# First projection tile over both column halves per weight slice, and the adjacency work one tile later

## What was changed

The first tile runs its two column halves together, slice by slice, as the weights arrive; x of tile 1 is loaded in the middle of the weights and is split behind them. The first loads of adj wait for weight slice 6 in place of slice 4. The first two degree passes move behind the copies of tile 1, all later passes and turned groups move by one tile (within a tile, pass 0 of a pair now stands behind the middle of an even tile, pass 1 at the head of an odd one), and a table, `turned`, says which groups go in the middle and at the end of a tile; over the last four tiles the groups are spread three at a time, and both passes of the last pair are in tile 30. Each odd degree pass waits on the even one of its pair.

```diff
--- before.py
+++ after.py
@@ -68,6 +68,17 @@
 DMA = 16
 
 
+def turned(t):
+
+    if t < 2:
+        return [], []
+    if t < NT - 4:
+        return ([2 * t - 4, 2 * t - 3], []) if t > 2 else ([], [0, 1])
+    last = 4 * (NT // 2)
+    return [(range(last - 12, last - 9), [last - 9]), ([], [last - 8, last - 7]),
+            ([last - 6, last - 5], []), (range(last - 4, last - 1), [last - 1])][t - (NT - 4)]
+
+
 def build(nc, x, adj, w_seq, a1, a2, w_out, b_out, out):
     seq_d = nc.dram_tensor("seq_d", (N, D), F32).ap()
     hid_d = nc.dram_tensor("hid_d", (2, N, D), F16).ap()
@@ -225,8 +236,9 @@
         def _(sp):
             sp.dma_start(xin[:, 0, :], x_t[0, :, :]).then_inc(x_loaded[0], DMA)
             for k in range(KT):
+                if k == KT // 2:
+                    sp.dma_start(xin[:, 1, :], x_t[1, :, :]).then_inc(x_loaded[1], DMA)
                 sp.dma_start(w_raw[:, k, :], w_seq[k * P:(k + 1) * P, :]).then_inc(w_loaded[k], DMA)
-            sp.dma_start(xin[:, 1, :], x_t[1, :, :]).then_inc(x_loaded[1], DMA)
             sp.dma_start(a_row[:, 0, :], a1.partition_broadcast(P)).then_inc(s.a_loaded, DMA)
             sp.dma_start(a_row[:, 1, :], a2.partition_broadcast(P)).then_inc(s.a_loaded, DMA)
 
@@ -347,7 +359,7 @@
                     pool.dma_start(adj_in[:, (r + 1) % 2, :], adj_t[r + 1, 0, :, :])\
                         .then_inc(adj_loaded[(r + 1) % 2], DMA)
 
-            pool.wait_ge(w_loaded[KT // 2], DMA)
+            pool.wait_ge(w_loaded[KT - 2], DMA)
             pool.dma_start(adj_in[:, 0, :], adj_t[0, 0, :, :]).then_inc(adj_loaded[0], DMA)
             pool.dma_start(adj_odd[:, :], adj_t[0, 1, :, :]).then_inc(s.odd_loaded, DMA)
             pool.wait_ge(w_loaded[KT - 1], DMA)
@@ -434,6 +446,7 @@
                     rows = adj_in[:, r % 2, :]
                 else:
                     act.wait_ge(s.odd_loaded, (r + 1) * DMA)
+                    act.wait_ge(s.degree_made, 2 * r + 1)
                     rows = adj_odd[:, :]
                 nc.scalar.activation(packed(r)[:, :, e], rows, ACT.Copy,
                                      accum_out=degree[:, r % 2, e:e + 1]).then_inc(s.degree_made, 1)
@@ -460,32 +473,35 @@
 
             def project_tile(t):
                 r, u = t // 2, t % 2
-                first, back = (2, r - 1) if u == 0 else (0, r)
-                if u == 0 and t > 0:
+                if t == NT - 2:
+                    degrees(r, 0)
+                elif u == 1 and 1 < t < NT - 1:
                     degrees(r, 1)
-                if t == 0:
+                seq_copy(t, u, 0)
+                if 0 < t < NT - 1:
+                    x_high(t + 1, 1 - u)
+                mid, end = turned(t)
+                for n in mid:
+                    adj_copy(n // 4, n % 4)
+                if t == NT - 2:
+                    degrees(r, 1)
+                elif u == 0 and t > 0:
+                    degrees(r, 0)
+                seq_copy(t, u, 1)
+                if t == 1:
                     degrees(0, 0)
-                seq_copy(t, u, 0)
-                if t + 1 < NT:
-                    x_high(t + 1, 1 - u)
-                if back >= 0:
-                    adj_copy(back, first)
-                    adj_copy(back, first + 1)
-                if t == 0:
                     degrees(0, 1)
-                if u == 1 and t + 1 < NT:
-                    degrees(r + 1, 0)
-                seq_copy(t, u, 1)
+                for n in end:
+                    adj_copy(n // 4, n % 4)
 
             x_high(0, 0)
             for k in range(KT):
                 act.wait_ge(w_loaded[k], DMA)
                 nc.scalar.activation(w_hi[:, k, :], w_raw[:, k, :], ACT.Copy, scale=W_SCALE)\
                     .then_inc(s.w_hi_made, 1)
+            x_high(1, 1)
             for t in range(NT):
                 project_tile(t)
-            for g in range(2, 4):
-                adj_copy(NT // 2 - 1, g)
 
             act.wait_ge(s.s1T_written, 1)
             for n in range(2):
@@ -606,13 +622,15 @@
                     .then_inc(s.seq_reduced, 1)
 
             def project_tile(t):
-                if t % 2 == 0 and t > 0:
+                if t == 2:
+                    fix_adj(0)
+                elif t % 2 == 1 and 1 < t < NT - 1:
                     fix_adj(t // 2)
                 scores(t, 0)
-                if t + 1 < NT:
+                if 0 < t < NT - 1:
                     x_low(t + 1, (t + 1) % 2)
-                if t == 0:
-                    fix_adj(0)
+                if t == NT - 2:
+                    fix_adj(t // 2)
                 scores(t, 1)
 
             x_low(0, 0)
@@ -621,6 +639,7 @@
                 nc.vector.scalar_tensor_tensor(out=w_lo[:, k, :], in0=w_raw[:, k, :], scalar=W_SCALE,
                                                in1=w_hi[:, k, :], op0=ALU.mult, op1=ALU.subtract)\
                     .then_inc(s.w_split, 1)
+            x_low(1, 1)
             dve.wait_ge(s.a_loaded, 2 * DMA)
             for t in range(NT):
                 project_tile(t)
@@ -893,12 +912,10 @@
 
 
 
-            def project(bank, lhs_hi, lhs_lo, r_hi, r_lo, n, arriving=False, into=proj_ps):
+            def project(bank, lhs_hi, lhs_lo, r_hi, r_lo, n, into=proj_ps):
                 cs = slice(n * HALF, (n + 1) * HALF)
                 for k in range(KT):
                     hi, lo = lhs_hi[:, k * P:(k + 1) * P], lhs_lo[:, k * P:(k + 1) * P]
-                    if arriving:
-                        pe.wait_ge(s.w_split, k + 1)
                     nc.tensor.matmul(into[bank], hi, r_hi[:, k, cs], start=(k == 0), stop=False)
                     nc.tensor.matmul(into[bank], hi, r_lo[:, k, cs], start=False, stop=False)
                     last = nc.tensor.matmul(into[bank], lo, r_hi[:, k, cs], start=False,
@@ -922,26 +939,42 @@
                 last.then_inc(s.adjT_written, 1)
 
             def project_tile(t):
-                r, u = t // 2, t % 2
-                first, back = (2, r - 1) if u == 0 else (0, r)
+                u = t % 2
+                mid, end = turned(t)
                 pe.wait_ge(s.xlo_made, t + 1)
                 for n in range(2):
                     if t > 1:
                         pe.wait_ge(s.seq_copied, 2 * (t - 2) + n + 1)
-                    project(2 * u + n, xT_hi[:, u, :], xT_lo[:, u, :], w_hi, w_lo, n, arriving=(t + n == 0))\
+                    project(2 * u + n, xT_hi[:, u, :], xT_lo[:, u, :], w_hi, w_lo, n)\
                         .then_inc(s.proj_written, 1)
                     if n == 0:
                         if t + 1 < NT:
                             transpose_x(t + 1, (t + 1) // 2, 1 - u)
-                        if back >= 0:
-                            transpose_adj(back, first)
-                            transpose_adj(back, first + 1)
+                        for i in mid:
+                            transpose_adj(i // 4, i % 4)
+                for i in end:
+                    transpose_adj(i // 4, i % 4)
+
+            def first_tile():
+
+                pe.wait_ge(s.xlo_made, 1)
+                for k in range(KT):
+                    if k == KT - 2:
+                        transpose_x(1, 0, 1)
+                    pe.wait_ge(s.w_split, k + 1)
+                    hi, lo = xT_hi[:, 0, k * P:(k + 1) * P], xT_lo[:, 0, k * P:(k + 1) * P]
+                    for n in range(2):
+                        cs = slice(n * HALF, (n + 1) * HALF)
+                        nc.tensor.matmul(proj_ps[n], hi, w_hi[:, k, cs], start=(k == 0), stop=False)
+                        nc.tensor.matmul(proj_ps[n], hi, w_lo[:, k, cs], start=False, stop=False)
+                        last = nc.tensor.matmul(proj_ps[n], lo, w_hi[:, k, cs], start=False, stop=(k == KT - 1))
+                        if k == KT - 1:
+                            last.then_inc(s.proj_written, 1)
 
             transpose_x(0, 0, 0)
-            for t in range(NT):
+            first_tile()
+            for t in range(1, NT):
                 project_tile(t)
-            for g in range(2, 4):
-                transpose_adj(NT // 2 - 1, g)
 
             pe.wait_ge(s.seq_reduced, 2 * NT + 2)
             for k in range(4):
```

## The computation

```
seq = (x @ W_seq).reshape(N, H, DH)                       # N 4096, D 1024, H 16, DH 64
score1 = einsum('nhd,d->hn', seq, a1)
score2 = einsum('nhd,d->hn', seq, a2)
scores = leaky_relu(score1[:, :, None] + score2[:, None, :], 0.2)
scores = scores + (1.0 - adj)[None, :, :] * MASK_VAL      # adj 4096 x 4096, 0 or 1
attn = softmax(scores, axis=-1)
hidden = einsum('hij,jhd->ihd', attn, seq).reshape(N, D)
y = elu(hidden @ W_out + b_out)
out = layernorm(x + y, axis=-1)
```

## Baseline

| | before |
|---|---|
| median of 3 runs | 2659.22 us |
| profiled execution | 2655.74 us, its span 2653.9 us |
| TensorE matmul busy | 2594.7 us (98%) |
| VectorE busy | 2369.8 us (89%) |
| ScalarE busy | 2081.2 us (78%) |
| TensorE busy from 20 to 30 us, granted clock | 4.74 of 10 us, 0.87 |
| TensorE busy from 30 to 40 us, granted clock | 5.72 of 10 us, 0.61 |
| TensorE busy from 40 to 80 us | 40.00 of 40 us |
| TensorE busy from 80 to 120 us | 36.29 of 40 us |
| TensorE busy from 200 to 400 us | 194.39 of 200 us |
| DMA busy share from 0 to 10, 20 to 30 and 200 to 300 us | 0.83, 1.04, 0.69 |

### One profiled run, no edit

The page is one execution under the profiler, slowest core; times in us unless marked ns, Lnnn a source line. Parts: engine busy times, 40 slices in busy tenths (PEclk is TensorE's granted clock), DMA queues, the critical chain, the costliest instruction groups (busy, mean ns, idle before and its releaser), DMA issues.

```text
span 2653.9 us, 87446 instructions
## 1 busy us (share of the span) xinstructions
PE 2594.7 (98%) x36620; PEld 2222.1 (84%) x36620; DVE 2369.8 (89%) x4456; ACT 2081.2 (78%) x1998; POOL 142.6 (5%) x149
## 2 busy tenths in 40 slices
PE   7999997999999999999999999999999999999998
PEld 3455555999999999999999999999999999944443
DVE  6776678999999999999999999999999999766666
ACT  5656566899999999999999999999999999622222
POOL 3342003000000000000000000000000000000000
PEclk9999998999999999999999999999999999999999
DMA  8786672111111111111211111111111111455554
GB/s 246 199 224 170 167 176 66 33 38 39 37 32 45 32 37 37 40 37 32 45 32 37 37 40 37 32 45 33 37 38 40 37 28 37 115 143 154 155 147 130
DMA packets 319529, 204.68 MB, mean 77 GB/s; under 512 B 280848, under 2 KB 281360, under 8 KB 315280
## 3 DMA queue, kind: packets, MB, share of 16 engines
q1 hardware_dynamic: 298512, 127.21, 19.8%
q0 software_dynamic: 7040, 41.95, 7.2%
q10 hardware_dynamic: 13824, 33.56, 3.3%
HBM read 164.13 MB, written 55.31 MB: 83 GB/s over the span
## 4 chain that ended last, share of the span: by engine, by line
PE 73%; issue 15%; DMA 6%; POOL 2%; DVE 2%; ACT 1%; ACTq 0%; SPq 0%; POOLq 0%; DVEq 0%
PE ps L965 69%; DMA adj_in<-in_adj 6%; PE ps L902 1%; PE ps L903 1%; PE ps L904 1%; ACT adj_in L438 1%; POOL adj_odd L344 0%; POOL rstd L420 0%; DVE prod L598 0%; ACT seq_o L455 0%; POOL rhs L404 0%; POOL vbuf L397 0%; DMA adjT<-in_L_gnn_W_seq 0%; PE ps L920 0%; DVE xT_lo L588 0%
## 5 line engine op out<-in xcount | busy, mean ns | idle before, releaser
L503 ACT ACTIVATE state<-s1row,s 128x1024 int8<-128x1024 f32 x1536 | 1617.5, 1138 | 45.4 <-PE ps L965 45.4
L965 PE MATMUL ps<-rhs,state 128*128 128x130 f16 x16384 | 1220.2, 220 | 15.0 <-DVE neg L720 15.0
L965 PE MATMUL ps<-rhs,neg 128*128 128x130 f16 x16384 | 1221.6, 220 | 2.9 <-DVE neg L720 2.9
L965 PEld LDWEIGHTS ps<-rhs,state 128*128 128x128 fp8e4 x16384 | 1003.8, 97 | 15.6 <-issue 15.5
L965 PEld LDWEIGHTS ps<-rhs,neg 128*128 128x128 fp8e4 x16384 | 1003.6, 97 | 3.3 <-issue 3.0
L705 DVE SCALAR_TENSOR_TENSOR state<-state,adjT 128x512 uint32<-128x512 uint32 x1024 | 703.8, 688 | 26.9 <-ACT state L503 24.3
L720 DVE TENSOR_SCALAR neg<-state 128x1024 uint16<-128x1024 uint16 x1024 | 429.8, 425 | 0.0
L692 DVE TENSOR_SCALAR state<-s1row,s 128x1024 uint8<-128x1024 f32 x512 | 384.3, 751 | 0.0
L902 PE MATMUL ps<-w_hi,xT_hi 128*128 128x512 f16 x512 | 197.0, 385 | 24.2 <-DVE xT_lo L588 19.7
L528 ACT ACTIVATE ev<-ps 128x1040 f32<-128x1040 f32 x128 | 132.8, 1037 | 88.6 <-PE ps L965 88.6
L903 PE MATMUL ps<-w_lo,xT_hi 128*128 128x512 f16 x512 | 197.0, 385 | 0.0
(11 more groups left out here) (95 smaller groups left out, 1693.6 us busy)
## 6 DMA issues: line engine op xcount, KB each, us to landing
s1row<-s_d SPq DMA_DIRECT2D x63, 512.0 KB, 4.0
xin<-in_x SPq DMA_DIRECT2D x32, 512.0 KB, 4.7
adj_in<-in_adj POOLq DMA_DIRECT2D x16, 1024.0 KB, 14.7
adj_odd<-in_adj POOLq DMA_DIRECT2D x16, 1024.0 KB, 10.5
seq_d<-seq_o ACTq DMA_DIRECT2D x64, 256.0 KB, 3.8
hid_d<-vbuf SPq DMA_DIRECT2D x128, 128.0 KB, 2.4
xres<-in_x SPq DMA_DIRECT2D x32, 512.0 KB, 5.0
out<-ybuf ACTq DMA_DIRECT2D x32, 512.0 KB, 5.0
```

Source lines behind the costliest of these rows:

```text
L503: nc.scalar.activation(state[:, slot, jj, :].bitcast(I8), s1row[:, slot_row, :], ACT.Sign, scale=-1.0, bias=ns2[:, head, j:j + 1]).then_in ...
L965: return nc.tensor.matmul(ps[:, k, br * V2:(br + 1) * V2], m[:, sl, jj, k * P:(k + 1) * P].bitcast(F8), rhs[:, par, j, br, :], start=start ...
```

## Forecast, written ahead of the run

The prediction took the ring of adjacency row loads, not TensorE, to bound the projection stage: 14 us won at the start, about 11 given back to the ring, 3 to 4 left, so 2655.5 us, range 2646 to 2661.

## Timing with the edit

The edit hardly moved the run time (+0.24%).

The changed kernel takes 2662.33 us (median of 13 runs, 2659.59 to 2666.90) against 2656.37 us before (13 runs beside them): ratio 1.0024, 95% interval 1.0016 to 1.0031, so 6 us slower. The traced execution took 2666.9 us, the longest of the 13; a second traced one, of the first experiment, took 2663.4 us and is read beside it.

What follows compares the result with a forecast made beforehand.

Steps and rivals of the forecast that it cites:

- the ring of adjacency loads: Projection stage: a row load takes about 15 us, then two 3.6 us degree passes release the next load.
- TensorE does not set the end, the loads of adjacency do.: Projection stage: row loads set its end, rounds of 25.35 us against about 24.6 for two tiles of TensorE.
- the thirteen rounds: Cycles of adjacency loads and degree passes from 55.57 to 385.06 us before the change, 25.35 us each; order kept.
- Tile 1 starts near 20.5 us instead of 34.28.: Stage start: x of tile 1, split right behind the weights, no longer waits for ScalarE's degree pass; 14 us won.
- About 2 us are lost in the ring.: First round: degree passes wait for tile 1's copies, near 32.4 us; load issued at 55.57 goes out near 57.5.
- At the end the work that hangs on the last load gets shorter.: Stage end: second pass and mask fix leave the path; last tile starts near 411.7, one more turned group (1.5 us).
- 3 to 4 us left: Whole projection stage: net gain after 14 us won at the start and about 11 given back to the ring.
- just ahead of that copy: Stage end: the last pair's first degree pass stands directly before the copy of the low part of x.
- 0.5 us more on each of 13 rounds: Ring rounds: x loads and stores of an earlier TensorE meet adjacency loads, making 2663 us; slower given 0.10.

Runs made afterwards that it cites:

- the first experiment: The changed kernel run again with no edit, for a second trace: 2662.09 us (12 runs), ratio 1.0017 to the kernel before.
- the four altered kernels: Changed kernel with tile 0 buffer, 2657.13 us; that plus first two passes earlier, 2655.81; last four tiles' order undone, 2651.01; last pair's first pass moved, 2657.11.

## Review

### Why the prediction was wrong

The forecast was 3 to 4 us faster (2655.5 us, 2646 to 2661); measured were 6 us slower, an outcome to which it gave 0.10. In the forecast's own sum the step that failed is the start of the ring of adjacency loads: 2 us lost were forecast, 8.9 and 8.2 us were lost in the two traces. In the kernel, the largest cost is the order that the change gives the last four tiles: with that order alone taken back, the kernel took 2651.01 us against 2662.09, 11 us less, and was 5.5 us faster than the kernel before. The late start of the loads is the second cause: with tile 0's rows in a buffer of their own the kernel took 2657.13 us, 5.0 us less.

- "TensorE does not set the end, the loads of adjacency do." Right at the start: with the first-tile part of the change alone, tile 1 starts about 11 us earlier and the kernel gains 2.2 us (2655.03 against 2657.25); its TensorE waits 8.67 us for the mask fix of the first pair. It is not the whole of the stage: before, between the loads of pairs 2 and 15, the chain of waits runs over the projection matmuls for 18.5% of the time, and four of the thirteen rounds took 24.1 to 24.4 us, which is TensorE's own pace for two tiles (12.1 us each where it does not wait).
- "Tile 1 starts near 20.5 us instead of 34.28." It was 24.27 us. From 10.24 us on TensorE waited for nothing in tile 0, but the first 14 of its 48 matmuls came one per 0.43 us and the others one per 0.215. This does not matter much, for the reason above.
- "About 2 us are lost in the ring." This step failed. The even part of pair 2 was loaded from 64.52 and 63.76 us, against 55.57 before and 57.5 forecast. The forecast let ScalarE finish the copies of tile 1 as soon as TensorE had their halves, near 32.4 us. In fact the second copy began at 40.39 and 39.62 us. A copy into the one `seq_o` also waits for the store of the tile before, and these stores now meet the first three adjacency loads of 1024 KB: the first half's, issued at 24.45 us (second trace 23.86), landed after 11.1 us (11.4), the second half's, issued at 25.61 us (25.00), after 14.7 us (14.5). Before, the first was issued at 29.43 us and took 7.9 us, and the copy behind it waited for TensorE until 41.36 us, so that no row of before showed the wait; it was in the source.
- The stores are about half of that miss. With tile 0's rows in a buffer of their own, pair 2 was still loaded only from 60.72 us. The second copy of tile 1 then followed TensorE at 34.90 us, not near 32.4, and the forecast let a load wait for the degree passes alone. The even part also waits for the turned groups of the pair whose buffer it takes, and the change had moved these to tile 3: with the buffer the odd pass of pair 1 ended at 56.5 us and the load went out at 60.72, behind the groups. How much the later issue of the first loads (15.71 us against 11.24) adds, no run tells.
- The Trainium skill, page "DMA: Bandwidth & Descriptors", section "Queues, rings and completion order", says that each DMA engine takes turns between its queues packet by packet, and that a transfer's completion is written only after every earlier write of that engine, of all its queues. The stores of 256 KB at 11.1 to 14.7 us agree with that, since both would make a small store behind large loads late; which of the two made it late, no run here tells.
- "At the end the work that hangs on the last load gets shorter." Right as a comparison with before, and in its size: from the issue of the last load to the score rows 42.4 and 41.0 us, against 45.7, so 3.3 and 4.7 us won. The forecast's terms give 3.8 (last load to last tile 5.3 us shorter, less 1.5 for one more turned group), but its sum of "3 to 4 us left" leaves these 1.5 us out: a last tile that starts at 411.7 instead of 415.02, with 1.5 us more in it, is 1.8 us. What it missed is how much more was to be had. Moving the adjacency work one tile later had by itself set the last tile free of the last load, and the spread order tied it to it again: with the order of the other tiles that stretch is 32.4 us long. The forecast placed the first pass of the last pair "just ahead of that copy" and counted no cost for it.
- Of the 11 us, about half is this pass: with it put behind the copy of x alone, the kernel was level with before (2657.11 against 2657.25), 5 to 6 us under the changed one. In the changed kernel ScalarE stood idle for 6.20 us ahead of it and TensorE for 5.17 us behind it, and after the idle time the granted clock was 0.50, so that 24 matmuls took 7.8 us instead of 5.2. The other half is the rest of the spread order. The traces show waits of TensorE in the last tile for the mask fix (1.95 us) or for a bank (1.24 us), a later second half of x for the scores, which end the stage, and about 1 us in the round ahead of the last load (26.26 to 26.50 us with the spread order, 25.31 without); their shares were not run one by one.
- The Trainium skill, page "TensorE: Matmul & The Clock Gate", section "What's actually happening", says that the clock gate has two states, half and full rate. The rows agree: 0.50 from 420 to 424 us, and 1.00 with the order of the last tiles taken back, where TensorE did not idle.
- "0.5 us more on each of 13 rounds" was the way to slower that the forecast named. Its 2663 us lies near the measured time by luck. The rounds did get longer, by 0.30 and 0.22 us on average, 4.0 and 2.9 us in all, but 2.2 and 2.0 us of that are in the last round alone. The rest, 1.8 and 0.9 us over twelve rounds, is within the scatter of single traces: these twelve rounds took 25.59 and 25.51 us in the changed kernel, 25.44 before, and 25.06 to 25.32 in the four altered kernels that run them in the same order as the changed one.

Of the changed kernel's two traces the first adds up as 8.9 us (start) + 4.0 (rounds) - 3.3 (from the last load on) = 9.7 us, the second as 8.2 + 2.9 - 4.7 = 6.4, the latter near the measured 6. The prices of start and tail are each measured alone: the start put right brings the kernel level with before (ratio 1.0002), the tail put right brings it below (0.9980). Both together were not run, so whether they add up stays open.

### What to carry to other kernels

Where a shift of work by one step buys slack, see that no step at the end takes it back: the last tile's inputs belong ahead, in the queue of an in-order engine, of anything that waits for the last load (11 us here). An "early" step in such a queue is only as early as all its waits, also those that were always met: here a single buffer with a store behind it held the queue up as soon as the store met a burst of loads (5.0 us). And where a ring of loads sets most of a stage, time the issues of one load per round and the stretch behind the last one, rather than the idle time of the busiest engine, and list everything that the issue waits for.

### What the runs showed of the hardware

- 256 KB stores that were issued while two or three loads of 1024 KB each, cast from fp32 to bf16, and one of 512 KB were in flight landed after 11.1 to 14.7 us in the two traces of the changed kernel. Over the whole first stage before, 64 such stores took 2.0 to 11.6 us, median 4.1. They came from another engine's queue than the loads.
- After 5.2 us without matmuls TensorE's first 12 ran at the lower level, one per 0.43 us, then one per 0.215 us. In the second trace, after 4.6 us, the first half of the last tile took 6.7 us, before 5.2.
- The wait of a copy for a store was put down to TensorE in one trace (10.12 us) and to the DMA in another (10.38 us), for the same instruction of the same kernel.
